# A cross-attention kernel whose head is reordered: zeros through the array during the first loads, x and its layer norm among the first units

### Which function is being tuned?

```python
def reference(x, ctx_4096, mask, wq, wk, wv, wo, A, B, Wr):
    x = x + xattn(_layernorm(x), ctx_4096, ctx_4096, mask, wq, wk, wv, wo)
    x = x + _L0_attn_ref(_layernorm(x))            # autocorrelation, top lags
    x = x + _L0_ffn_ref(_layernorm(x), A, B, Wr)   # 4 low-rank experts, top 2
    return x

def xattn(query, key, value, mask, wq, wk, wv, wo):
    q = (query @ wq) ; k = (key @ wk) ; v = (value @ wv)   # per head
    q, k = _apply_rope(q, 0), _apply_rope(k, 0)
    raw = jnp.einsum('bhqd,bhkd->bhqk', q, k) / scale
    attn = jax.nn.softmax(raw + mask, axis=-1)
    return (jnp.einsum('bhqk,bhkd->bhqd', attn, v) ...) @ wo
```

### Which lines change?

- VectorE writes zeros to a tile, and TensorE multiplies it 8 times (results are overwritten) ahead of its first unit.
- The first key product is done as high x high, low x high, high x low, each as soon as its parts are there.
- x and the identity are loaded after unit 8 instead of 16; the rotation tables after the fourth query unit instead of ahead of the first.
- The layer norm stands on VectorE behind unit 12 instead of behind unit 19, its root on ScalarE behind unit 13; the splitting of transposed x stands behind units 16 (high) and 17 (low), ahead of the query units.
- On TensorE the transposes of x stand inside the second key projection (behind its fifth chunk), the seeding behind it; the second value projection stands whole behind the query projection and ahead of the query transposes, where it was in pieces around both.
- On VectorE both key rotations stand behind all query units; the key splits are interleaved with the rest.

```diff
@@ -49,7 +49,10 @@
 FIRST_W = WK_U + WV_U + CTX_U
 FIRST_WK1 = FIRST_W + W_U
 PRO_U = FIRST_WK1 + WK_U
-X_AFTER = 16
+X_AFTER, TABLES_AFTER = 8, 3
+
+NORM_AFTER, ROOT_AFTER, XT_HI_AFTER, XT_LO_AFTER = 12, 13, 16, 17
+WARM = 8
 STEP_U = W_U + WV_U + WK_U
 CTX1 = PRO_U + STEP_U * (HKV - 1)
 STEP7_U = CTX1 + CH
@@ -179,7 +182,7 @@
             sem(n) for n in ("x_in", "tab_in", "mask_in", "late_in", "out_done"))
         qtab_in, screen_in = sem("qtab_in"), sem("screen_in")
         unit_hi, unit_lo = sem("unit_hi"), sem("unit_lo")
-        ones_set = sem("ones_set")
+        ones_set, warm_set = sem("ones_set"), sem("warm_set")
         ln_bn, ln_ag, ln_var, ln_rstd, ln_out = (sem(n) for n in ("ln_bn", "ln_ag", "ln_var", "ln_rstd", "ln_out"))
         ln_log, ln_exp = sem("ln_log"), sem("ln_exp")
         xt_ps, xt_h, xt_l, seeded = sem("xt_ps"), sem("xt_h"), sem("xt_l"), sem("seeded")
@@ -251,10 +254,11 @@
                 if n == X_AFTER:
                     sp.dma_start(soft[:, 0:D], x).then_inc(x_in, 16)
                     sp.dma_start(ident[:, :], ident_d).then_inc(x_in, 16)
-            sp.dma_start(cosk[:, :], cos_k).then_inc(tab_in, 16)
-            sp.dma_start(sink[:, :], sin_k).then_inc(tab_in, 16)
             for i in range(W_U):
                 load_pro(FIRST_W + i, wq_u[0, i])
+                if i == TABLES_AFTER:
+                    sp.dma_start(cosk[:, :], cos_k).then_inc(tab_in, 16)
+                    sp.dma_start(sink[:, :], sin_k).then_inc(tab_in, 16)
             sp.dma_start(cosq[:, :], cos_q).then_inc(qtab_in, 16)
             sp.dma_start(sinq[:, :], sin_q).then_inc(qtab_in, 16)
             load_mask(0)
@@ -452,26 +456,38 @@
                         mm.then_inc((x1_left, x1_all)[n], 1)
 
 
+
+            pe.wait_ge(warm_set, 1)
+            for i in range(WARM):
+                nc.tensor.matmul(blk(ps, 0), pt_hi[:, 0:P], blk(pt_hi, 0), start=True, stop=True)
+            first = (blk(wk_hi, 0, P), blk(wk_lo, 0, P), blk(ctx_hi, 0), blk(ctx_lo, 0))
+            pe.wait_ge(unit_hi, 2)
+            nc.tensor.matmul(blk(pk, 0), first[0], first[2], start=True, stop=False)
+            pe.wait_ge(unit_lo, 1)
+            nc.tensor.matmul(blk(pk, 0), first[1], first[2], start=False, stop=False)
+            pe.wait_ge(unit_lo, 2)
+            nc.tensor.matmul(blk(pk, 0), first[0], first[3], start=False, stop=False)
             for c in range(CH):
-                k_project(0, 0, chunks=(c,), ctx_at=lambda c: first_unit("ctx", c), again=False)
+                if c > 0:
+                    k_project(0, 0, chunks=(c,), ctx_at=lambda c: first_unit("ctx", c), again=False)
                 v_project(0, 0, first_unit("wv", c // 4) + 1, chunks=(c,), again=False)
-            k_project(0, 1, ctx_at=lambda c: first_unit("ctx", CH + c), again=False)
+            second_half = lambda c: first_unit("ctx", CH + c)
+            k_project(0, 1, chunks=range(0, 5), ctx_at=second_half, again=False)
             pe.wait_ge(x_in, 32)
-            for n in range(2):
-                mm = nc.tensor.matmul(blk(py, n), ident[:, :], blk(soft, n), start=True, stop=False)
-            mm.then_inc(seeded, 1)
             pe.wait_ge(ln_out, 1)
             for n in range(2):
                 for c in range(4):
                     mm = nc.tensor.transpose(ps[:, n * UW + c * P:n * UW + (c + 1) * P],
                                              soft[:, D + n * UW + c * P:D + n * UW + (c + 1) * P], ident[:, :])
                 mm.then_inc(xt_ps, 1)
-            v_project(0, 1, chunks=range(0, 3), again=False)
+            k_project(0, 1, chunks=range(5, CH), ctx_at=second_half, again=False)
+            for n in range(2):
+                mm = nc.tensor.matmul(blk(py, n), ident[:, :], blk(soft, n), start=True, stop=False)
+            mm.then_inc(seeded, 1)
             pe.wait_ge(xt_l, 2)
             q_project(0, lambda j: Unit(FIRST_W + j), again=False)
-            v_project(0, 1, chunks=range(3, 7), again=False)
+            v_project(0, 1, again=False)
             q_transposes(0, again=False)
-            v_project(0, 1, chunks=range(7, CH), again=False)
             v_transposes(0, 0)
 
             def step_0(s, at):
@@ -609,12 +625,15 @@
                 act.wait_ge(ln_log, n)
                 nc.scalar.activation(c["rec"], c["log"], ACT.Exp, scale=-0.5).then_inc(ln_exp, 1)
 
-            def k_his(m, again=True):
+            def k_hi_part(m, b, again=True):
+                act.wait_ge(k_rot, KB * m + b + 1)
+                if again:
+                    act.wait_ge(scored, 4 * m)
+                nc.scalar.copy(blk(k_hi, b), blk(krot, b)).then_inc(k_h, 1)
+
+            def k_his(m):
                 for b in range(KB):
-                    act.wait_ge(k_rot, KB * m + b + 1)
-                    if again:
-                        act.wait_ge(scored, 4 * m)
-                    nc.scalar.copy(blk(k_hi, b), blk(krot, b)).then_inc(k_h, 1)
+                    k_hi_part(m, b)
 
             def vt_copy(m, b):
 
@@ -680,19 +699,19 @@
 
             for n, kind, j in PROLOGUE:
                 unit(Unit(n), blk({"wk": wk_hi, "wv": wv_hi, "ctx": ctx_hi}[kind], j))
-            root(1)
-            for j in range(4):
+                if n == ROOT_AFTER:
+                    root(1)
+                if n == XT_HI_AFTER:
+                    for h in range(2):
+                        act.wait_ge(xt_ps, h + 1)
+                        nc.scalar.copy(blk(xt_hi, h), blk(ps, h)).then_inc(xt_h, 1)
+            for j in range(W_U):
                 unit(Unit(FIRST_W + j), blk(w_hi, j))
-            for n in range(2):
-                act.wait_ge(xt_ps, n + 1)
-                nc.scalar.copy(blk(xt_hi, n), blk(ps, n)).then_inc(xt_h, 1)
-            for j in range(4, W_U):
-                unit(Unit(FIRST_W + j), blk(w_hi, j))
-            k_his(0, again=False)
             act.wait_ge(seeded, 1)
-            act.wait_ge(ln_out, 1)
             vt_copy(0, 0)
+            k_hi_part(0, 0, again=False)
             q_his_0(0, again=False)
+            k_hi_part(0, 1, again=False)
             vt_copy(0, 1)
             for j in range(WK_U):
                 unit(Unit(FIRST_WK1 + j), blk(wk_hi, j), (kproj, KB))
@@ -842,9 +861,12 @@
                 dve.wait_ge(k_mul, 3 * (KB * m + b + 1))
                 nc.vector.tensor_tensor(blk(krot, b), blk(krot, b), kswap[:, :], ALU.add).then_inc(k_rot, 1)
 
+            def k_lo_part(m, b):
+                lo(blk(k_lo, b), blk(krot, b), blk(k_hi, b), k_l, (k_h, KB * m + b + 1))
+
             def k_los(m):
                 for b in range(KB):
-                    lo(blk(k_lo, b), blk(krot, b), blk(k_hi, b), k_l, (k_h, KB * m + b + 1))
+                    k_lo_part(m, b)
 
             def v_los(m):
                 for b in range(KB):
@@ -917,24 +939,26 @@
                    (o_h, 2 * (s - HKV) + 2))
 
 
+            nc.vector.memset(blk(pt_hi, 0).bitcast(F32), 0.0).then_inc(warm_set, 1)
             nc.vector.memset(ones[:, :], 1.0).then_inc(ones_set, 1)
             for n, kind, j in PROLOGUE:
                 unit(Unit(n), *{"wk": (wk_hi, wk_lo), "wv": (wv_hi, wv_lo), "ctx": (ctx_hi, ctx_lo)}[kind], j)
-            dve.wait_ge(x_in, 32)
-            layer_norm(soft[:, 0:D], soft[:, D:2 * D], 1, 1)
-            for j in range(2):
+                if n == NORM_AFTER:
+                    dve.wait_ge(x_in, 32)
+                    layer_norm(soft[:, 0:D], soft[:, D:2 * D], 1, 1)
+                if n == XT_LO_AFTER:
+                    for h in range(2):
+                        lo(blk(xt_lo, h), blk(ps, h), blk(xt_hi, h), xt_l, (xt_h, h + 1))
+            for j in range(W_U):
                 unit(Unit(FIRST_W + j), w_hi, w_lo, j)
             dve.wait_ge(tab_in, 32)
             rotate(0, 0, again=False)
-            for n in range(2):
-                lo(blk(xt_lo, n), blk(ps, n), blk(xt_hi, n), xt_l, (xt_h, n + 1))
-            for j in range(2, W_U):
-                unit(Unit(FIRST_W + j), w_hi, w_lo, j)
-            rotate(0, 1)
             dve.wait_ge(qtab_in, 32)
             rotate_q(0)
-            k_los(0)
+            k_lo_part(0, 0)
+            rotate(0, 1)
             q_lo_0(0)
+            k_lo_part(0, 1)
             for j in range(WK_U):
                 unit(Unit(FIRST_WK1 + j), wk_hi, wk_lo, j)
 
```

### Where does the old version spend its time?

How to read it: one execution, slowest core, us unless ns; L and a number is a source line. 1 busy time by engine, 2 the same in 40 slices (tenths; PEclk the granted TensorE clock), 3 DMA queues, 4 the chain that set the end, 5 groups by cost and what they waited for, 6 DMA issues and landing times.

```text
span 610.7 us, 9134 instructions
## 1 busy us (share of the span) xinstructions
PE 595.3 (97%) x2983; PEld 497.1 (81%) x2983; DVE 422.5 (69%) x886; ACT 276.2 (45%) x517; POOL 0.2 (0%) x4
## 2 busy tenths in 40 slices
PE   6989999999999999999999999999999999999977
PEld 4778888888888888888888888888888888888764
DVE  5789669394875929487895848587584858758574
ACT  6636253352724426172754436263443626343452
POOL 0000000000000000000000000000000000000000
PEclk9989999999999999999999999999999999999997
DMA  7845215051330505123460515023051512302520
GB/s 272 322 141 162 81 35 164 8 172 34 104 102 3 177 26 172 34 93 115 138 207 35 172 35 171 36 79 117 10 172 34 172 34 77 128 1 70 206 71 35
DMA packets 34401, 64.41 MB, mean 105 GB/s; under 512 B 3984, under 2 KB 4368, under 8 KB 34256
## 3 DMA queue, kind: packets, MB, share of 16 engines
q1 hardware_dynamic: 34384, 64.20, 31.9%
HBM read 63.66 MB, written 0.52 MB: 105 GB/s over the span
## 4 chain that ended last, share of the span: by engine, by line
PE 93%; DVE 3%; DMA 2%; ACT 1%; SPq 0%; issue 0%; DVEq 0%
PE pa L322 9%; PE pa L321 9%; PE pa L320 9%; PE pk L320 9%; PE pk L321 9%; PE pk L322 9%; PE ps L320 7%; PE ps L321 7%; PE ps L322 7%; PE pa L405 5%; PE py L320 2%; PE py L321 2%; PE py L322 2%; PE pa L355 2%; DMA raw<-ctx_u_dram 2%; DVE ctx_lo L800 1%
## 5 line engine op out<-in xcount | busy, mean ns | idle before, releaser
L320 PE MATMUL pk<-ctx_hi,wk_lo 128*128 128x512 f32 x256 | 103.3, 403 | 5.5 <-DVE ctx_lo L800 5.5
L887 DVE CUSTOM_DVE_ANT_0 soft<-ps,maskt 128x512 f32<-128x512 f32 x64 | 43.7, 687 | 83.2 <-PE pa L355 72.9
L320 PE MATMUL pa<-ctx_hi,wv_lo 128*128 128x512 f32 x256 | 101.2, 395 | 0.0
L321 PE MATMUL pk<-ctx_lo,wk_hi 128*128 128x512 f32 x256 | 100.5, 393 | 0.0
L322 PE MATMUL pk<-ctx_hi,wk_hi 128*128 128x512 f32 x256 | 100.5, 392 | 0.0
L322 PE MATMUL pa<-ctx_hi,wv_hi 128*128 128x512 f32 x256 | 100.3, 392 | 0.0
L321 PE MATMUL pa<-ctx_lo,wv_hi 128*128 128x512 f32 x256 | 100.2, 392 | 0.0
L800 DVE TENSOR_TENSOR w_lo<-raw,w_hi 128x512 fp32r<-128x512 f32 x128 | 79.8, 684 | 0.2
L602 ACT CAST w_hi<-raw 128x512 fp32r<-128x512 f32 x128 | 72.6, 621 | 5.3 <-DMA raw<-wo_u_dram 2.4
L622 ACT COPY soft<-pa 128x512 f32<-128x512 f32 x32 | 18.7, 584 | 123.0 <-PE pa L322 123.0
L320 PEld LDWEIGHTS pk<-ctx_hi,wk_lo 128*128 128x128 f32 x256 | 48.5, 190 | 15.0 <-DVE ctx_lo L800 5.5
(11 more groups left out here) (146 smaller groups left out, 978.8 us busy)
## 6 DMA issues: line engine op xcount, KB each, us to landing
raw<-wkv_u_dram SPq DMA_DIRECT2D x64, 256.0 KB, 3.5
raw<-wq_u_dram SPq DMA_DIRECT2D x64, 256.0 KB, 3.8
raw<-wo_u_dram SPq DMA_DIRECT2D x64, 256.0 KB, 3.4
raw<-ctx_u_dram SPq DMA_DIRECT2D x32, 256.0 KB, 3.8
maskt<-mask_dram SPq DMA_DIRECT2D x4, 256.0 KB, 4.4
q<-tab_f_dram SPq DMA_DIRECT2D x1, 1024.0 KB, 4.9
inverse<-tab_i_dram SPq DMA_DIRECT2D x1, 514.0 KB, 6.1
soft<-x_dram SPq DMA_DIRECT2D x1, 512.0 KB, 3.7
```

The lines of the kernel that those rows point to most:

```text
L320: nc.tensor.matmul(acc, st_lo, mv_hi, start=first, stop=False)
L321: nc.tensor.matmul(acc, st_hi, mv_lo, start=False, stop=False)
L887: nc.vector.tensor_tensor_reduce(out=blk(soft, i), in0=blk(ps, i % 2), in1=blk(maskt, i % 2), scale=1.0, scalar=LOWEST, op0=ALU.add, op1=A ...
```

### How fast was the old version?

| | |
|---|---|
| time, median of 3 | 610.98 us (609.5 to 611.69) |
| the profiled execution | 612.46 us, span 610.7 us |
| TensorE matmul busy | 595.3 us (97%) |
| VectorE busy | 422.5 us (69%) |
| ScalarE busy | 276.2 us (45%) |
| granted TensorE clock, mean | 0.99 |

### Faster or slower?

New time over old: 1.0095, so slower.

| | before | changed |
|---|---|---|
| time, median | 610.85 us (4 runs, 609.5 to 611.69) | 616.91 us (4 runs, 614.76 to 618.06) |
| ratio to before | | 1.0095, 95% interval 1.0064 to 1.0126 |
| the profiled execution | 612.46 us, span 610.7 | 614.76 us, span 612.9 |
| first score product starts | 43.74 us | 48.00 us |
| transposes for the second norm start | 593.59 us | 598.91 us |

The account below looks back on a forecast made before the run. The prediction took the kernel as bound by TensorE (97% busy), its time moving with the first score product. Scores near 42.7 against 43.74 us gave about 1.0 us; it took 1.6, predicting 609.4 us, range 606.4 to 611.9.

Parts of the forecast that it names:

- Its sum: Start of the first scores: near 42.7 us against 43.74, so about 1.0 us gained.
- the 1.6 us that it took instead: Whole kernel: gain taken above the summed 1.0 us, as waits for loads may overlap better than counted.
- x ahead of unit 9 delays the units: Loads: 576 KB of x and identity ahead of units 9 to 16, 1.8 us at 320 GB/s; unit 12 split at 17.5.
- VectorE ends the norm: VectorE behind unit 12: the early norm takes 3.4 us from 17.5; TensorE has no new unit until about 21.4 us.
- The step that failed: Units 13 to 19, low half of x, eight query units end near 32.8 us; query projection near 35.7.
- The gain of 2.6 us for slow first products: TensorE's first 13 projections, 0.43 us each against 0.23 later: 2.6 us, most removed by zeros and high-half-first start.
- The second wait and the 1.8 us behind it: TensorE's 1.99 us wait for low transposed x, then 9 slow products costing 1.8 us; early norm should remove the wait.
- the rival that the prediction gave: TensorE waits about 2 us around the norm, clock halves, x transposed 1.8 us later: 612.0 us; no separate chance given.
- The tail of VectorE's list: Behind the query projection: second value projection 5.4 us, transposes 0.45, splits 1.1 to 1.3; scores start near 42.7 us.

### Why was the prediction wrong?

The prediction was 609.4 us with a range of 606.4 to 611.9; measured were 616.91 us, and 0.95% slower instead of slightly faster. Its sum gave a gain of 1.0 us; the 1.6 us that it took instead rested on no row.

**The main cause.** The new order leaves the loads standing still twice ahead of the query weights: from 20 to 22 us (28 GB/s), when the loads in flight have landed and VectorE, at the early layer norm from 17.0 to 20.7 us, has freed no slot; and from 26 to 28 us (11 GB/s), behind ScalarE's wait of 4.08 us for the transposes of x. A unit's slot in the ring is loaded again only when VectorE has split what is in it, so a split that stops stops the loads. Before, the 1 MB of rotation tables, which need no slot, and six query units were issued by 23.5 us, about the start of the norm, and kept the loads at 391 to 406 GB/s through it (23 to 27 us); the change put the tables behind four query units that wait for slots. From 20 to 30 us 1.8 MB less were moved, the split of the last query unit ended at 39.4 us instead of 35.5, and the first score product began at 48.00 instead of 43.74 us. That these gaps are the cause was tested by closing them. With the tables issued ahead of the norm's gap and the splits of transposed x behind the last context unit, the changed kernel began its scores at 42.07 us, and its ratio to the kernel before fell from 1.0095 to 1.0022 (0.9997 to 1.0046). Closing one gap alone brought 0.97 us (the tables, ratio 1.0057) or 1.15 us (the splits, ratio 1.0089) at the scores; both together 5.93 us (each of one profiled execution). With one of them open the last query unit still came late (38.4 and 38.2 us, against 33.5 with both closed). So the gaps account for 4.5 us of the 5.8 by the ratios; the other 1.3 us is within the noise of that run and has no cause shown.

**What was right.** That TensorE's work from the first scores on is nearly fixed: from there to the second norm's transposes it took 549.85 us before and 550.91 us after, the 1 us more being part of the loss. That x ahead of unit 9 delays the units: unit 12 was split by 17.1 us, forecast 17.5. That VectorE ends the norm by 20.7 us (forecast 17.5 + 3.4) and TensorE gets no new unit until 21.35 us (forecast 21.4). Two small errors cancelled there: the unit was 0.4 us early, and the norm took 3.7 us, as it had in the kernel before, where its last piece ends at 25.92 + 0.81 = 26.73 us and not at 26.5.

**The step that failed.** "Units 13 to 19, the low half of x and eight query units (15 x 0.64 + 1.3 us, with small waits) end near 32.8 us". It was 39.4. The work was sized well (units 13 to 16 took 2.49 us, 0.62 each); the "small waits", some 1 us in that sum, were 8.1 us. The sum walked along VectorE's list alone. It never asked when ScalarE reaches unit 17, though its copy of transposed x stands ahead of it and waits for TensorE, nor how many bytes are in flight when all six slots are full.

**The gain of 2.6 us for slow first products.** The forecast priced 13 slow first products at 0.20 us each. They did run slower, but what stands behind them waits for VectorE and the loads. With the zeros and the high-half-first start alone, the kernel took 610.41 us, ratio 1.0013 (0.9987 to 1.0039). It was through the second key projection only 0.6 us sooner, as TensorE now waited 1.4 us for splits, and met the same 1.99 us wait.

**The second wait and the 1.8 us behind it.** The forecast had it removed by the early norm. The wait moved: TensorE waited 1.97 us for unit 17, at 27.22 us, and the products from 29.0 to 33.3 us ran at the lower clock. This was the form of the rival that the prediction gave (a wait, the clock down, 612.0 us). It had the direction, but not the load gap, which is the cause of the loss. The slow products themselves cost nothing at the scores: behind them TensorE waited for the last query units again (0.15 us at 38.11 and 0.38 us at 39.45 us).

**The tail of VectorE's list.** The forecast put 9.9 us between the last query unit's split and the scores, by TensorE's list: the rest of the query projection, 24 products of the second value projection (24 x 0.23 is 5.5, not 5.4), transposes and splits. 8.6 passed, and they were VectorE's: TensorE was ready first and waited 1.22 us for the low half of q. Both key rotations, q's rotation and the splits stand there in one piece: 8.55 us from the first rotation to the end of q's split after, 8.56 with both gaps closed, and 8.16 us from the second rotation on in the kernel before, whose first rotation had filled an earlier place. In the changed kernel, with either gap closed and with both closed, the scores began 8.6 us after the end of the last query unit's split. So each microsecond by which that unit is late is a microsecond at the scores. That is what turned late loads into late scores.

**With both gaps closed there is still no gain.** The profiled execution was 0.67 us ahead of the kernel before at the second norm's transposes (592.92 against 593.59 us), while the times have it at 1.0022 with an interval that just includes 1. Two things on record bear on it. First, the profiled execution of the kernel before is a long one, 612.46 us against a median of 610.85: its clock fell behind the 1.99 us wait and again in the last stretch. With the zeros added and the clock kept behind that wait, the kernel before began the scores at 42.47 us and reached those transposes at 592.27, so against such an execution the lead of 1.67 us at the scores is 0.4 us, and at the transposes it is a loss of 0.65 us. Taken on one chip, the executions with a mean granted clock of 0.999 or more took 605.8 us on the core for the kernel before (one execution) and 608.6 to 609.8 us with both gaps closed (three). Second, about 1 us is lost behind the first scores (550.85 against 549.85 us to those transposes). Of that, 0.6 us is at the next key product: VectorE splits the weights for it 1.2 us after the first score product instead of 0.6, and the second key split, which the change put behind q's, stands ahead of them. What makes up the rest, and whether the early norm or the place of the rotations has a part in it, was not tested.

The Trainium skill's page "DMA: Bandwidth & Descriptors", section "Anatomy of one DMA — SWDGE (gpsimd) path", says that DMA engines do not wait on semaphores and that any such wait happens on the issuing sequencer before dispatch. The section is about loads issued from GpSimd; here SyncE issues them, and the trace agrees for it: the tables, which wait for nothing, were issued at 27.56 us because four loads that wait stood ahead of them in SyncE's list.

### What carries over to other kernels?

Where loads go through a ring of slots, count for each pause of the engine that frees the slots how many bytes are in flight or can be issued without a slot; put loads that need no slot into the queue just ahead of the pause. When a piece is moved earlier in one engine's list, follow what stands behind it on that engine too: here a copy that waited 4 us for TensorE held up the splits, then the ring, then the loads, and the delay showed at the last query unit, 15 us later. When two stalls feed the same chain, closing either alone may bring far less than its share (here 1.0 and 1.15 us at the scores, against 5.9 for both), so test them together before the theory is dropped. And before two profiles are compared, see where each lies among the times of its kernel: here one was 1.6 us above its median and the other 2.2 us below.

### What did the runs show of the hardware?

- Products of zeros bring TensorE's higher clock as others do. In the changed kernel the eight of them, from 1.46 us on, stood 0.44 us apart, and from 4.96 us on the products that wait for nothing stood 0.23 us apart; in the kernel before, without them, the first 13 products, from 5.50 us on, stood 0.43 us or more apart. In the kernel before with the zeros added, the first three products (5.04 to 6.3 us) still stood 0.43 us apart, and those from 7.5 us on that wait for nothing 0.23. The profile's granted clock reads 1.00 over all of these, so the distance of the products is what shows it. The Trainium skill's page "TensorE: Matmul & The Clock Gate", Part 1, says that the default state is throttled and that activity releases the throttle; the traces agree.
- The same wait of 1.99 us was followed by the lower clock in one execution (the kernel before, granted 0.71 from 30 to 35 us) and by the full one in another (the kernel before with the zeros added, granted 1.00).
- The last 17 us of the kernel take 14.0 us when the clock stays up, 3 us or half a per cent of the whole: it did in one of eight profiled executions. One profile can hide most of a change of 0.95% in that way.
